# Cross attention over 6404 keys in units of 256 queries instead of 512

### What does this kernel compute?

```python
q = x @ wq.T + bq
k = y @ wk.T + bk
v = y @ wv.T + bv
...
score = jnp.einsum('bhqd,bhkd->bhqk', q, k) * scale
attn = jax.nn.softmax(score, axis=-1)
out = jnp.einsum('bhqk,bhkd->bhqd', attn, v)
out = out.transpose(0, 2, 1, 3).reshape(B, SQ, E)
return out @ wo.T + bo
```

### Which lines change?

A unit now has 256 queries of a head pair (32 units). A tick still is 128 queries by 496 keys, so a unit has 26 instead of 52. A second-pass step still covers two key tiles, but a bank of scores now holds one head's 256 queries for both tiles, so that an exponential stays 512 wide, except for the two of 256 at a unit's odd last tile; each step has one tick and one group of four value matmuls. Ticks run 8 ahead instead of 6. The prologue puts the same value tiles and key projections between half as many ticks. Each unit's sums (256 wide) are copied out after its successor's second exponential instead of its fourth. The folds still take 512 queries each, 16 in all; in the last unit they stand from the tenth step on instead of the fourth.

```diff
@@ -49,17 +49,19 @@
 VW = NH * (HD + 1)
-NU = 2 * NPAIR
+QW = 256
+PARTS = NT // QW
+NU = PARTS * NPAIR
 NC = -(-KV // HALF)
-TICKS = 4 * NC
-AHEAD = 6
+TICKS = 2 * NC
+AHEAD = 8
 IMAGE_FROM = 4
...
 PROBS = 12
-EXPS = 2 * KT
+EXPS = 2 * STEPS
 FLIP_AT = 2
 TICK = 496
-FLIP_EXP = 4 * ((TICKS - AHEAD) // 2) + 2
+FLIP_EXP = 2 * (TICKS - AHEAD) + 3
 VSTEPS = -(-KT // 2)
...
@@ -1009,19 +1011,20 @@
     def score_bank(u, e):
-        return LAST[e % 6] if u == NU - 1 else S[e % 3]
+        n = u * EXPS + e
+        return LAST[n % 3 if e < 2 else (e + 1) % 6] if u == NU - 1 else S[n % 3]
 
     def bank_chunk(n):
-        c = n // 4
+        c = n // 2
         return c, c * TICK, min(TICK, KV - c * TICK)
...
         def deliver(u):
-            g, hf = u // 2, u % 2
+            g, hf = divmod(u, PARTS)
             sp.wait_ge(mt_ready, u + 1)
...
                 r = 64 * h + SPLIT_ROWS
-                sp.dma_start(x.qs[r:r + 2, g, hf * HALF:(hf + 1) * HALF], mt[8 * h:8 * h + 8, :]).then_inc(rows_in, 16)
+                sp.dma_start(x.qs[r:r + 2, g, hf * QW:(hf + 1) * QW], mt[4 * h:4 * h + 4, :]).then_inc(rows_in, 16)
 
@@ -1033,35 +1036,38 @@
         x.stack_keys(sp, 1, 0, KP, x.stacked1)
+        deliver(1)
         for g in range(1, NPAIR):
...
                 x.stack_queries(sp, g, h, 0, NT, q_stacked[g])
-        for u in range(1, NU):
+        for u in range(2, NU):
             deliver(u)
-            if u == NU - 3:
+            if u == NU - 6:
                 sp.wait_ge(keys_in, STACK * (NPAIR - 2))
                 image.load(sp)
-            if u >= 2 and u % 2 == 0 and u // 2 + 1 < NPAIR:
+            if u >= PARTS and u % PARTS == 0 and u // PARTS + 1 < NPAIR:
                 sp.wait_ge(scores, u * EXPS)
-                x.stack_keys(sp, u // 2 + 1, 0, KP, keys_in)
+                x.stack_keys(sp, u // PARTS + 1, 0, KP, keys_in)
         sp.wait_ge(rows_in, 32 * NU)
...
         def max_tick(u, n):
-            g, hf, (c, lo, width), qt = u // 2, u % 2, bank_chunk(n), n % 4
+            (g, hf), (c, lo, width), qt = divmod(u, PARTS), bank_chunk(n), n % 2
             s = slot(u, n)
...
             if n == 0:
-                if u == 2:
+                if u == PARTS:
                     pe.wait_ge(x.stacked1, STACK)
-                elif u and u % 2 == 0:
-                    pe.wait_ge(keys_in, STACK * (u // 2 - 1))
-                if u < 2:
-                    pe.wait_ge((q_split, q_second)[u], (1, STACK)[u])
-                elif u % 2 == 0:
+                elif u and hf == 0:
+                    pe.wait_ge(keys_in, STACK * (g - 1))
+                if u == 0:
+                    pe.wait_ge(q_split, 1)
+                elif u == PARTS // 2:
+                    pe.wait_ge(q_second, STACK)
+                elif hf == 0:
                     pe.wait_ge(q_stacked[g], STACK)
@@ -1069,7 +1075,7 @@
                 ins = nc.tensor.matmul(A[s % 2][:, h, 0:width],
-                                       x.qs[64 * h:64 * h + SPLIT_ROWS, g, hf * HALF + qt * P:hf * HALF + (qt + 1) * P],
+                                       x.qs[64 * h:64 * h + SPLIT_ROWS, g, hf * QW + qt * P:hf * QW + (qt + 1) * P],
                                        x.ks[g % 2][64 * h:64 * h + SPLIT_ROWS, lo:lo + width], start=True, stop=True)
@@ -1077,16 +1083,17 @@
             pe.wait_ge(hl_ready, u + 1)
-            nc.tensor.transpose(A[s % 2][0:16, 0, 0:P // 2].bitcast(BF16), hl[:].rearrange("p a b c -> p (a b c)"),
+            nc.tensor.transpose(A[s % 2][0:8, 0, 0:P // 2].bitcast(BF16), hl[:].rearrange("p a b c -> p (a b c)"),
                                 m.identb[:]).then_inc(flip_ps, 1)
...
                 pe.wait_ge(folded, u)
-            pe.wait_ge(sums_out, u + 1)
+            pe.wait_ge(sums_out, 2 * u + 2)
             for qt in range(4):
-                ins = nc.tensor.transpose(FOLD[:, qt * P:(qt + 1) * P], x.ao[:, u, qt * P:(qt + 1) * P], m.ident[:])
+                lo = (qt % 2) * P
+                ins = nc.tensor.transpose(FOLD[:, qt * P:(qt + 1) * P], x.ao[:, 2 * u + qt // 2, lo:lo + P], m.ident[:])
             ins.then_inc(fold_ps, 1)
@@ -1094,61 +1101,60 @@
                 max_tick(u, n)
-                if u and n == FLIP_AT - 1:
-                    flip(u - 1)
-            elif n == FLIP_AT - 1:
+            ticks += 1
+
+        def turn():
+
+            u, n = ticks // TICKS, ticks % TICKS
+            if u and n == FLIP_AT:
                 flip(u - 1)
-            ticks += 1
-
-        def score(u, t, h):
-            g, hf, e = u // 2, u % 2, 2 * t + h
-            n = u * EXPS + e
+
+        def score(u, j):
+
+            g, hf = divmod(u, PARTS)
+            e = 2 * j
+            n = u * EXPS + e + 1
             if u == NU - 1 and e >= 6:
                 pe.wait_ge(probs, n - 5)
-            elif u == NU - 1 and e >= 3:
+            elif u == NU - 1 and e >= 2:
                 pe.wait_ge(max_done, NU * TICKS)
+                if e == 4:
+                    pe.wait_ge(probs, u * EXPS)
             elif n >= 3:
                 pe.wait_ge(probs, n - 2)
-            rows = slice(64 * h, 64 * h + SPLIT_ROWS + 2)
-            nc.tensor.matmul(score_bank(u, e), x.ks[g % 2][rows, t * P:(t + 1) * P],
-                             x.qs[rows, g, hf * HALF:(hf + 1) * HALF], start=True, stop=True).then_inc(scores, 1)
-
-        def value_step(u, j, part):
-            n0 = u * EXPS + 4 * j
-            tiles = range(2 * j, min(2 * j + 2, KT))
-            cols = slice(0, HALF) if part is None else slice(part * HALF // 2, (part + 1) * HALF // 2)
-            if part != 1:
-                pe.wait_ge(probs, n0 + 2 * len(tiles))
-                if u and j == 0:
-                    pe.wait_ge(sums_out, u)
-            for t in tiles:
+            for t in range(2 * j, min(2 * j + 2, KT)):
                 for h in range(2):
-                    k = 2 * (t % 2) + h
-                    v = t * VW + (2 * (u // 2) + h) * (HD + 1)
-                    ins = nc.tensor.matmul(PV[32 * k:32 * k + 32, cols], vs[:, v:v + 32], x.prob[:, (n0 + 2 * (t % 2) + h) % PROBS, cols],
-                                           start=t < 2 and part != 1, stop=t >= KT - 2 and part != 0)
-            if part != 0:
-                ins.then_inc(values, 1)
+                    rows = slice(64 * h, 64 * h + SPLIT_ROWS + 2)
+                    lo = (t % 2) * QW
+                    ins = nc.tensor.matmul(score_bank(u, e + h)[:, lo:lo + QW], x.ks[g % 2][rows, t * P:(t + 1) * P],
+                                           x.qs[rows, g, hf * QW:(hf + 1) * QW], start=True, stop=True)
+                    if t == min(2 * j + 1, KT - 1):
+                        ins.then_inc(scores, 1)
+
+        def value_step(u, j):
+            n0 = u * EXPS + 2 * j
+            pe.wait_ge(probs, n0 + 2)
+            if u and j == 0:
+                pe.wait_ge(sums_out, u)
+            for t in range(2 * j, min(2 * j + 2, KT)):
+                for h in range(2):
+                    k, lo = 2 * (t % 2) + h, (t % 2) * QW
+                    v = t * VW + (2 * (u // PARTS) + h) * (HD + 1)
+                    ins = nc.tensor.matmul(PV[32 * k:32 * k + 32, 0:QW], vs[:, v:v + 32], x.prob[:, (n0 + h) % PROBS, lo:lo + QW],
+                                           start=t < 2, stop=t >= KT - 2)
+            ins.then_inc(values, 1)
 
         def attend(u, j):
-            tiles = range(2 * j, min(2 * j + 2, KT))
-            score(u, tiles[0], 0)
-            score(u, tiles[0], 1)
+
+            score(u, j)
             if u < NU - 1:
                 next_tick()
-                if u or j:
-                    value_step(*((u, j - 1) if j else (u - 1, STEPS - 1)), 0)
-            if len(tiles) > 1:
-                score(u, tiles[1], 0)
-                score(u, tiles[1], 1)
+            if u or j:
+                value_step(*divmod(u * STEPS + j - 1, STEPS))
             if u < NU - 1:
-                next_tick()
-                if u or j:
-                    value_step(*((u, j - 1) if j else (u - 1, STEPS - 1)), 1)
-            else:
-                value_step(*((u, j - 1) if j else (u - 1, STEPS - 1)), None)
-                if 4 <= j < 4 + NU - 1:
-                    fold(j - 4)
+                turn()
+            elif 10 <= j < 9 + 2 * NPAIR:
+                fold(j - 10)
 
@@ -1174,25 +1180,26 @@
         pe.wait_ge(keys.k_top, 5)
-        for n in range(TICKS):
+        tiles = 0
+        for n in range(TICKS + AHEAD):
             next_tick()
-            if n < KT:
-                value_tile(n)
-            if n % 5 == 1 and EARLY_KEYS + n // 5 < NC:
-                keys.project(pe, EARLY_KEYS + n // 5)
-        for n in range(AHEAD):
-            next_tick()
+            while tiles < KT and (TICKS + FLIP_AT) * tiles < KT * (n + 1):
+                value_tile(tiles)
+                tiles += 1
+            if n % 2 == 1 and EARLY_KEYS + n // 2 < NC:
+                keys.project(pe, EARLY_KEYS + n // 2)
+            turn()
```

(38 more changed lines are left out.)

### Where does the old version spend its time?

One profiled execution on the slowest core, in us unless ns is written; L12 is line 12 of the kernel. 1 busy time (PEld: TensorE's weight loads), 2 busy tenths in 40 slices (PEclk: granted clock), 3 DMA queues, 4 the chain that ended last, 5 costly groups with the idle time before them and its releaser, 6 DMA issues. The chain is left out here.

```text
span 1749.2 us, 33421 instructions
## 1 busy us (share of the span) xinstructions
PE 1648.5 (94%) x13206; PEld 533.2 (30%) x13206; DVE 1486.4 (85%) x1791; ACT 1218.6 (70%) x2136; POOL 277.8 (16%) x250
## 2 busy tenths in 40 slices
PE   6989999999999999999999997999979999998698
PEld 3342222222222222222222223334533333332343
DVE  6789999999999999999999956696577887875645
ACT  3318999999999999999999997664254333343422
POOL 2310000000000000000000020701625444455000
PEclk9658999999999999999999998999989999999799
DMA  4204111020020110200230002111100000000010
GB/s 104 26 6 51 14 16 16 2 30 2 2 30 2 19 13 1 31 2 1 31 86 2 2 1 86 36 37 50 49 1 1 1 1 1 1 22 0 7 36 25
DMA packets 23718, 36.79 MB, mean 21 GB/s; under 512 B 6509, under 2 KB 18383, under 8 KB 22784
## 3 DMA queue, kind: packets, MB, share of 16 engines
q1 hardware_dynamic: 23560, 34.65, 10.4%
HBM read 22.55 MB, written 0.52 MB: 13 GB/s over the span
## 5 line engine op out<-in xcount | busy, mean ns | idle before, releaser
L1275 DVE TENSOR_REDUCE at_mx_sb<-ps 128x2 f32<-128x992 f32 (+1 forms) x832 | 922.0, 1180 | 18.1 <-PE ps L1071 15.7
L1260 ACT ACTIVATE ca_prob_sb<-ps 128x512 f32<-128x512 f32 x1632 | 883.4, 599 | 33.5 <-PE ps L1113 21.6
L1128 PE MATMUL ps<-ca_prob_sb,ca_vs_sb 128*32 128x256 f32 (+1 forms) x6320 | 526.8, 399 | 11.1 <-ACT ca_ao_sb L1212 7.3
L1071 PE MATMUL ps<-ca_ks_sb,ca_qs_sb 48*128 48x496 bf16 (+1 forms) x1664 | 322.7, 385 | 4.8 <-DVE at_mx_sb L1275 3.7
L1113 PE MATMUL ps<-ca_qs_sb,ca_ks_sb 50*128 50x512 bf16 x1632 | 315.7, 388 | 0.0
L1128 PEld LDWEIGHTS ps<-ca_prob_sb,ca_vs_sb 128*32 128x32 f32 x6320 | 127.2, 108 | 338.4 <-ACT ca_prob_sb L1260 177.0
L2678 ACT ACTIVATE vl_prob_sb<-ps 128x1024 f32<-128x1024 f32 x104 | 104.7, 1007 | 176.3 <-PE ps L2563 170.3
L1113 PEld LDWEIGHTS ps<-ca_qs_sb,ca_ks_sb 50*128 50x128 bf16 x1632 | 76.8, 93 | 327.4 <-ACT ca_prob_sb L1260 314.1
L2795 POOL TENSOR_TENSOR vl_total_sb<-vl_total_sb,vl_prob_sb 128x512 f32<-128x512 f32 x96 | 135.2, 1408 | 131.3 <-ACT vl_prob_sb L2678 128.1
L2690 DVE TENSOR_REDUCE vl_mx_sb<-ps 128x2 f32<-128x1024 f32 (+1 forms) x112 | 125.6, 1140 | 24.4 <-PE ps L2541 23.7
L1349 POOL CAST at_hl_sb<-at_top_sb 128x8 bf16<-128x8 f32 x16 | 3.0, 189 | 892.3 <-DVE at_top_sb L1282 892.3
(11 more groups left out here) (510 smaller groups left out, 1395.9 us busy)
## 6 DMA issues: line engine op xcount, KB each, us to landing
ca_ks_sb<-im_work_sb SPq DMA_DIRECT2D x14, 306.0 KB
mi_weights_sb<-m_w SPq DMA_DIRECT2D x16, 256.0 KB, 3.1
ca_ks_sb<-im_work_sb SPq DMA_DIRECT2D x14, 204.0 KB
im_work_sb<-ctx_T SPq DMA_DIRECT2D x1, 2401.5 KB, 13.4
mi_even_sb<-c_even SPq DMA_DIRECT2D x1, 2048.0 KB, 9.5
mi_anchors_sb<-c_odd SPq DMA_DIRECT2D x1, 2048.0 KB, 7.8
mi_anchors_sb<-c_odd_back SPq DMA_DIRECT2D x1, 2048.0 KB, 8.0
ca_ao_sb<-ctx_rows SPq DMA_DIRECT2D x3, 576.0 KB, 11.6
```

The costliest lines, as they stand in the source:

```text
L1071: ins = nc.tensor.matmul(A[s % 2][:, h, 0:width], x.qs[64 * h:64 * h + SPLIT_ROWS, g, hf * HALF + qt * P:hf * HALF + (qt + 1) * P], x.ks[g ...
L1128: ins = nc.tensor.matmul(PV[32 * k:32 * k + 32, cols], vs[:, v:v + 32], x.prob[:, (n0 + 2 * (t % 2) + h) % PROBS, cols], start=t < 2 and p ...
L1260: nc.scalar.activation(x.prob[:, n % PROBS, :], score_bank(u, e), ACT.Exp, scale=scale).then_inc(probs, 1)
L1275: nc.vector.tensor_reduce(mx[:, u % 2].rearrange("p (h t) c -> p h t c", h=2)[:, :, qt, c:c + 1], A[s % 2][:, :, 0:width], AX.X, ALU.max). ...
```

### How long did it take before?

| what | value |
|---|---|
| median of 3 runs (lowest to highest) | 1755.08 us (1749.84 to 1759.27) |
| time of the profiled execution | 1750.99 us |
| span of the profiled execution | 1749.2 us |
| busy in the span: TensorE, VectorE, ScalarE | 94%, 85%, 70% |
| 400 to 700 us: TensorE, VectorE, ScalarE busy | 295.8, 297.8, 289.7 us |
| first reduction of a maximum starts at | 62.23 us |
| first exponential of the second pass starts at | 133.52 us |
| last sums copied out by ScalarE, start | 1059.68 us |

### What was predicted before the run?

VectorE's wide reductions were taken to set the pace between first and last maximum; 27 - 4 + 8 = 31 us later there, less 10 us at the end, gave 21 us longer, about 1775 us; predicted 1774 us, 80% range 1750 to 1798.

### Did it help?

Run time went up by 0.88%.

The changed kernel took 1770.48 us in the median (1767.68 to 1771.94, 4 runs) against 1754.97 us of the kernel before (1749.84 to 1759.27): a ratio of 1.0088, 95% interval 1.0066 to 1.0111. The same kernel timed again beside the one before gave 1768.62 against 1756.47 us, 1.0064 (1.0044 to 1.0083). The profiled execution spans 1765.9 us.

What follows compares the result with a forecast made beforehand.

Steps and rivals of the forecast that it cites:

- no reduction is saved, and skipped ones come back: First to last maximum on VectorE: all 832 wide reductions stay; 24 skipped before the first exponential return later, 27 us.
- the prologue gets only 4 us shorter: Front of the kernel: the first exponential comes some 4 us earlier, with 34 ticks instead of 58 before it.
- TensorE as the limit of the prologue: Prologue: priced by TensorE's ticks, 51 value tiles and six key projections, 62 us, plus 7 us for six more ticks.
- borders add about 8 us: Steady stretch: sixteen more small maxima, 0.26 us each at the old size, and unit borders add about 8 us.
- the end gains 10 us and not the 28 of a halved unit: Last maximum to final fold: start, folds and VectorE's 21 us of work take 51.5 us where exponentials needed 61.
- the steady rate stays: Steady stretch: rate taken as unchanged, since loads of half-width scores should hide behind matmuls.
- The strongest way to the other side: Prologue ends 15 us earlier, borders cost nothing, last unit gives back 25 us: about 1740 us; chance of faster 0.18.
- the 21 of the sum: Whole change: 31 us later for the last maximum less 10 us gained at the end, 21 us longer.

### Why was the prediction right, and where its steps were off?

In these terms: a unit is a head pair with 512 queries before and 256 now; a tick is one wide reduction of scores to maxima on VectorE, with the matmuls on TensorE that feed it; the prologue is the time from the first wide reduction to the first exponential; a value tile is one of the 51 pieces of the value projection, which TensorE does in the prologue; a border is the passage from one unit to the next; a fold turns the sums of 512 queries back on TensorE, and VectorE divides them.

The main cause of the measured outcome: the change leaves VectorE's 832 wide reductions as they are, about 1.1 us each, and they fill the time from the first to the last maximum. That time rose by 18.9 us, from 947.3 to 966.1 us in the profiles: 6.6 us in the prologue, where VectorE now idles 18.3 us instead of 10.8, and 12.3 us between the first exponential and the last maximum, where sixteen more unit borders cost 0.76 us each. The halved last unit gave back only 6.7 us, since the end of the stage passed from ScalarE to VectorE. 18.9 - 6.7 = 12.2 us, and 0.9 us more between the final fold and the next stage. The later stages then took 684.8 us instead of 680.8 in the first pair of traces and 681.7 in the repeated one. The medians moved by 15.5 us in one comparison and 12.2 in the other; with executions of one kernel 4 to 10 us apart, what they moved beyond the 12.2 us is not told apart from this spread.

**That no reduction is saved, and skipped ones come back: right.** The prediction said that a prologue with 34 reductions instead of 58 does 24 too few, which return at 1.108 us each, 27 us. The stretch from the first exponential to the last maximum grew by 38.85 us: 26.6 for these and 12.3 for borders.

**That the prologue gets only 4 us shorter: this step failed.** It became 20.0 us shorter, 61.3 us from the first reduction to the first exponential instead of 81.3. Two errors stand behind it. The start of the maxima stood at 62.2 us in the table, the first group in the cut-out that was read, and it was 52.3. And TensorE's work for the new prologue was added up to 62 us and 7 for the last six ticks, 69 in all, where it took 54.4 and 7.3, counted from TensorE's first tick. The mis-sized term is the value tile: it was priced at 0.7 us each for all 51, but two in a row take 1.15 us, and the first eight ran at a granted clock of 1.00, two in 0.6 us. So the front cost 26.6 - 20.0 = 6.6 us and not 23.

TensorE as the limit of the prologue was right in part: with 38 of the 51 value tiles left out of the changed kernel, an estimated 22 us of work, the prologue fell by another 6.8 us, TensorE then waited 5.29 us for keys, and the one run took 1765.52 us. The prediction also did not look at the clock behind its prices. TensorE's granted clock was 0.50, its lower level of 1.2 GHz, from about 60 us to behind the first exponential, in both kernels. A tick with two value tiles took 1.68 us at that level and 0.93 us at 1.00, the level of 2.4 GHz, while a reduction takes VectorE 1.1 to 1.2 us. In the changed kernel the clock fell while TensorE waited 2.65 us for ScalarE; in the kernel before it fell as well, after waits of only 0.3 us. By these durations the prologue would keep VectorE busier at 1.00, but no run had that, so this is not shown.

**That borders add about 8 us: mis-sized.** Two units of 29.39 us against one of 58.02 make 0.76 us per added border, over sixteen 12.2 us. Half of it is idle time of VectorE while TensorE waits for two copies by ScalarE, 0.26 us for the turned maxima and 0.24 us for the sums; 0.27 us come from the reductions running in more and shorter blocks. How much hangs on the earlier copy of the sums shows when it alone is put back to the fourth exponential: the borders grew by 1.09 us each, the length of two exponentials, and the kernel took 1803.59 us beside 1755.88 us of the kernel before. The small maximum itself, at half the elements (52 for 104), still took 207 ns instead of 261. The Trainium skill, in "VectorE: DVE Perf Modes", section "The TRN2 errata", says that VectorE operations with sources in SBUF pay a fixed cost per instruction; these two durations agree with it.

**That the end gains 10 us and not the 28 of a halved unit: right in kind, mis-sized by 3 us.** The prediction let a train of folds, nine at TensorE's pace, and then 21 us of VectorE's work bound the end. Measured: 6.7 us gained. The last unit's first exponential came 8.2 us after the last maximum and the first fold reached VectorE 20.5 us after it, where 17.5 were forecast; from the tenth fold to the final one it was 21.1 us, as forecast. Two runs show that this train is the bound. With the folds alone put back to the fourth step the stretch from the last maximum to the final fold was 6.5 us shorter, and the kernel took 1761.08 us beside 1755.88 of before. With VectorE's work on weights and thresholds moved into its idle time ahead of the first fold it was 8.4 us shorter, and the kernel took 1759.20 us. So 52 exponentials instead of 102 were not what the end hung on.

**That the steady rate stays: right.** TensorE's loads of score weights doubled from 1632 to 3264. Its score matmuls were busy 324.1 us instead of 315.7, and VectorE's reductions kept their spacing within a unit, 17.65 us for 16 and 47.34 us for 43 before, 1.10 us each. The Trainium skill, in "Perfetto Trace Analysis", opens by calling matmul busy time a bad metric because matmuls are pipelined; here TensorE reads 294.8 of 300 us busy in the changed kernel (400 to 700 us), and twice the loads were still hidden.

The strongest way to the other side, a denser prologue and free borders, came half true: the prologue did end 16 us earlier than forecast. Borders and VectorE's train at the end took most of that away. So the total came near the forecast by luck in part: a front taken 16 us too dear stood against borders and an end taken some 7.5 us too cheap, and the cross attention alone grew by 12 us and not by the 21 of the sum. That sum was also carried on loosely: 1755 + 21 is 1776, where it has 1775 and then 1774.

### What carries over to other kernels?

Smaller units shorten the prologue and the tail of a pipeline only where the engine that sets the pace is kept fed in them; here the 24 reductions skipped at the front returned later at full price, so compare that engine's idle time in the prologue and not the prologue's length. Look up the granted clock of the prologue before pricing it, as one step here took 0.93 us at one level and 1.68 at the other. Before counting on a shorter tail, list what every other engine still has to do there, as a train of folds and unrelated work on VectorE stood right behind the exponentials here. And find the first event of a stage by name, never by the first row of a cut-out.

### What did the runs show of the hardware that was not expected?

The same later stages, whose lines no kernel here changed, took 680.1 to 684.8 us from one trace to the next. In the changed kernel's slower trace parts of them ran at a granted clock of 0.90 and 0.89, where before it was 1.00. Those 4 us are a third of the 12 us that the stage itself grew by, and only stretches between named events keep the two apart.

The whole prologue but its first 7 us ran at a granted clock of 0.50 in both kernels, while TensorE was busy 65.65 of 72 us there before and 46.53 of 51 us in the changed one.
